# Fifteen pairs of transposed session inputs in free tiles, one store of h per step, action rows loaded for two steps

## The chip, the cores and the metric

One Trainium2 chip, one NeuronCore. The metric is the device time of one launch in microseconds; of several runs the median counts. The engines are named as the profile names them: PE (matrix products), DVE (vector), ACT (activation functions), POOL (here it mostly issues indirect gathers), SP (it issues the plain transfers). A DMA engine is one of the sixteen that move the core's data.

## The reference

A batch of 1024 rows goes through a recommender. What bears on the change is the session part, with T = 30 time steps:

```python
sess = jnp.concatenate([emb_item[past_interactions_sess], emb_act[past_actions_sess]], axis=2)
sess = _bigru_layer(sess, gru_wih0, gru_whh0, gru_bih0, gru_bhh0)
sess = _bigru_layer(sess, gru_wih1, gru_whh1, gru_bih1, gru_bhh1)
pooled_sess = jnp.max(sess, axis=1)
```

A layer runs a GRU forward and another backward over the steps (h = (1 - z) n + z h) and joins the two outputs. Beside it, ten past items are gathered and pooled by a maximum (`pooled`), five single features are gathered (`e_item`, `e_last`, `e_lci`, `e_city`, `e_cp`), four small ones are looked up, products and sums are formed, and all of it passes batch norm, a dense layer of 1852 outputs with ReLU, a second batch norm, a dense layer of 256 outputs and a last product with a sigmoid. An id beyond its table is taken as the last row of the table; most id inputs are drawn up to about 500,000, the item table has 62,500 rows.

## The kernel before

The batch lies on the free axis, 1024 wide, in two chunks of 512 (`c` = 0, 1). The program is written out by hand for each engine, with semaphores; nothing is scheduled by a tool. A step `S` of layer 0 runs the forward direction at time S and the backward one at time 29 - S together, so step S needs x of times S and 29 - S: the pair `j`. Steps S and 29 - S need the same pair, with its two tiles in opposite order.

**Gathers.** POOL (the line of `gather` is L391) issues 240 indirect gathers of 128 rows for the 15 pairs, 16 to a pair, into a ring of two pairs (`ring`). PE transposes a quarter of a pair at a time into PSUM (`transpose_quarter`, L477, semaphore `s_t`), ACT copies it out (`evacuate`, L707, `s_ev`). Steps 0 to 13 run while pairs 1 to 14 arrive; from step 15 on no new pair is needed. After the pairs POOL gathers past column 0, waits until all pairs are transposed (`s_t`), and gathers past columns 1 to 9 (into the same ring, four slots) and the five features (into `E`, slots 0 to 4), column and feature in turn. DVE takes the running maximum over a column in `past_max(k)` (L975).

**Where x goes.** Pairs 6 to 14 are kept in free tiles (`kept`). Pairs 0 to 5 go through the two tiles `xe`; ACT stores them to DRAM (`store_pair`, L711 and L712, tensor `session_x_T`) and waits for such a store before it writes the tile again (`s_xd`). In steps 15 to 20 SP loads them back (`load_x`, L294 and L295) for steps 24 to 29.

**A step.** PE multiplies x (`x_product`, L492 to L506), then h (`h_product`, L518 and L527); ACT forms the gates r, z (L716 to L720) and n (L729); DVE does the rest (`head` L949, `cell` L955 to L967). L967 writes the new h into one of two tiles `h[:, 0/1]`, so it must wait until the store of h of two steps earlier has landed (`s_hs`, one per tile and chunk). SP stores each chunk as soon as it is there: `store_h`, L312 and L314, for the two directions, to `layer_h_T`. SP also loads the action ids of one step, for both directions, four steps ahead (`load_actions`, L300 and L301), which DVE compares into a one-hot operand (`build_onehot`, L942). Everything that SP issues goes through one queue in order.

**After layer 0.** PE transposes the five gathered features and the pooled column (`FEATURES`, L584; the pooled one is the sixth group, L589 makes the rest), but only once all five features are gathered and both chunks of the last h are there. Layer 1 then reads h back from `layer_h_T` (`load1`, L305 and L306), and the dense layers follow (L619 and on). The tile `other` (continuous features, neighbour prices) is filled at the start: DVE clears it (L893), SP loads it (L340 to L344), ACT squares 20 of its rows (L736).

Of the kernel before, what the change touches and what calls it, by code (L numbers as in the profile page):

```python
# [13 lines left out]
P = 128  # L14
H = 64
# [7 lines left out]
KEPT = 6  # L23
FROM_DRAM = T - KEPT
LOOP = 4
NPAST = 10
STATS_END = T // 2 + 7
# [6 lines left out]
SMALL = T + 4  # L34
# [19 lines left out]
def rec_kernel(nc, d, out):  # L54

    xT_dram = nc.dram_tensor("session_x_T", (T, P, B), F32, kind="Internal").ap()
# [4 lines left out]
    with ctx:  # L61
# [54 lines left out]
        with ExitStack() as gru:  # L116
# [5 lines left out]
            gb("unused", [P, 12 * P])  # L122
# [3 lines left out]
            work = gb("work", [P, 14 * B])  # L126

# [22 lines left out]
        kept = {8: (0, 1), 9: (2, 3), 10: (4, 5), 11: (7, 8), 12: (12, 13)}  # L150
        kept = {j: [XH[:, k, :] for k in tiles] for j, tiles in kept.items()}
        kept[6], kept[7] = [[xs[:, par, f, :] for f in range(2)] for par in range(2)]
        kept[13], kept[14] = xe_of[1], xe_of[0]

        def pair_x(j):

            return kept[j] if j >= KEPT else xe_of[j % 2]

        def step_x(S):

            j = T - 1 - S
            return pair_x(S if S < PAIRS else (j if j >= KEPT else PAIRS - 1 - (S - FROM_DRAM)))

# [16 lines left out]
        feat_rows = XH[:, 6, 0:B // 2].bitcast(BF16)  # L180
# [26 lines left out]
        s_xd = [sem(f"pair_x_stored{i}") for i in range(2)]  # L207
        s_xs = [sem(f"step_x_loaded{i}") for i in range(2)]
        s_xback = [sem(f"stored_x_back{i}") for i in range(KEPT)]
        s_ar = [sem(f"step_actions_loaded{i}") for i in range(4)]  # L210
# [6 lines left out]
        s_hs = [[sem(f"h{i}_stored{c}") for c in range(C)] for i in range(2)]  # L217
# [51 lines left out]
        def _(sp):  # L269
# [21 lines left out]
            def load_x(S):  # L291

                x = step_x(S)
                sp.dma_start(x[0], xT_dram[S]).then_inc(s_xback[S - FROM_DRAM], 16)  # L294
                sp.dma_start(x[1], xT_dram[T - 1 - S]).then_inc(s_xback[S - FROM_DRAM], 16)  # L295

            def load_actions(S):

                slot = S % 4
                sp.dma_start(act_rows[0:32, slot, :], small_dram[S].partition_broadcast(32)).then_inc(s_ar[slot], 16)  # L300
                sp.dma_start(act_rows[64:96, slot, :], small_dram[T - 1 - S].partition_broadcast(32))\  # L301
                    .then_inc(s_ar[slot], 16)
# [5 lines left out]
            def store_h(S, to):  # L308
                for c in range(C):

                    sp.wait_ge(s_h, 2 * S + c + 3)
                    sp.dma_start(h0_dram[S, 0:H, c * CW:(c + 1) * CW], h[0:H, to, c, :])\  # L312
                        .then_inc(s_hs[1 - to][c], 16)
                    sp.dma_start(h0_dram[T - 1 - S, H:P, c * CW:(c + 1) * CW], h[H:P, to, c, :])\  # L314
                        .then_inc(s_hs[1 - to][c], 16)

            sp.wait_ge(s_small, 16)
            for S in range(2):
                load_actions(S)
# [8 lines left out]
            for S in range(2, 4):  # L328
                load_actions(S)
# [5 lines left out]
            for k in range(NS):  # L335
                sp.dma_start(feat_rows[32 * k:32 * k + 32, :], small_dram[T + k].partition_broadcast(32))\
                    .then_inc(s_frow, 16)

            sp.wait_ge(s_c2, 1)
# [5 lines left out]
            sp.dma_start(w2r[:, 2], d["w2"][:, MT]).then_inc(s_w2[2], 16)  # L345
            for S in range(T):
                if S + 4 < T:
                    sp.wait_ge(s_oh, S + 1)
                    load_actions(S + 4)
                store_h(S, (S + 1) % 2)  # L350
# [919 lines left out]
```

## Time and profile before

| | us |
|---|---|
| median of 3 runs | 1203.54 (1201.84 to 1208.61) |
| the profiled execution | 1215.17 |
| its span | 1213.4 |
| PE busy | 997.8 |
| DVE busy | 680.1 |
| POOL busy | 465.5 |
| ACT busy | 447.4 |

The profiled execution is one run, 1% above the median; the stretches below are taken from it. Its time line has four parts: the pairs arrive and steps 0 to 13 run with them (to 340 us), steps 14 to 29 of layer 0 (to 560 us), layer 1 (575 to 890 us), the dense layers (from 890 us).

### The profile page before, as it was taken

To read this page: it belongs to the slowest core of one execution; us is meant where nothing else is said; L and a number is where in the kernel's file an instruction comes from. 1 tells how busy PE (TensorE), PEld (TensorE's weight loads), DVE (VectorE), ACT (ScalarE), POOL (GpSimd) and SP (SyncE) were. 2 spreads that over 40 slices of the span, in tenths; PEclk is the share of its full clock that TensorE was granted. 3 is DMA by queue.
4 is the path that set the end of the run, shared out by engine and by line. 5 is a ranking of instruction groups with operands and counts; after the bars stand their busy time and mean duration, and the time that the engine had idled before them with its cause. 6 is when DMAs were issued, how large, how long until landed. Compare 5 with 4: busy or idle time off the path is not lost.

```text
span 1213.4 us, 14318 instructions
## 1 busy us (share of the span) xinstructions
PE 997.8 (82%) x4955; PEld 443.7 (37%) x4970; DVE 680.1 (56%) x1105; ACT 447.4 (37%) x644; POOL 465.5 (38%) x414
## 2 busy tenths in 40 slices
PE   1676777877599645898679998799979999999996
PEld 0222222222122111224122222122247777777774
DVE  4133233442357323676999999998866434434342
ACT  0333233442344312354345565355652121212122
POOL 6777777777557776201950007910000000000000
PEclk9898888988899877899889999999989999999998
DMA  5999999999999999523113332133401212121110
GB/s 94 110 135 119 91 129 109 84 96 66 63 84 160 109 165 124 95 55 104 70 70 108 135 104 104 70 104 110 172 33 37 74 37 73 37 73 45 65 42 0
DMA packets 44984, 107.96 MB, mean 89 GB/s; under 512 B 13382, under 2 KB 16514, under 8 KB 44936
## 3 DMA queue, kind: packets, MB, share of 16 engines
q0 software_dynamic: 11520, 23.62, 30.7%
q1 hardware_dynamic: 31688, 77.40, 19.4%
q10 hardware_dynamic: 1728, 6.29, 1.3%
q8 instruction: 32, 0.52, 0.2%
q14 instruction: 16, 0.13, 0.0%
HBM read 85.05 MB, written 22.09 MB: 88 GB/s over the span
## 4 chain that ended last, share of the span: by engine, by line
PE 43%; POOL 14%; DVE 13%; DMA 12%; issue 11%; SPq 6%; ACT 1%; DVEq 1%; ACTq 0%
PE ps L619 19%; POOL work L391 14%; DMA work<-in_emb_item,ids_ok 9%; PE ps L492 6%; PE ps L649 4%; PE ps L518 3%; PE ps L527 3%; DMA layer_h_T<-h 3%; DVE work L962 3%; PE ps L496 3%; DVE work L957 3%; DVE work L949 2%; DVE XH L1016 2%; SPq L312 2%; DVE st L1030 2%
## 5 line engine op out<-in xcount | busy, mean ns | idle before, releaser
L391 POOL DMA_INDIRECT work<-in_emb_item,ids_ok x312 | 308.8, 990 | 139.5 <-issue 93.0
L518 PE MATMUL ps<-h,wh 64*64 64x512 f32 x960 | 142.9, 647 | 75.2 <-DVE h L967 75.2
L492 PE MATMUL ps<-work,wx 128*64 128x512 f32 x736 | 200.7, 671 | 1.6 <-ACT XH L786 1.6
L949 DVE SCALAR_TENSOR_TENSOR work<-ps,bhh,XH 128x512 f32<-128x512 f32 x60 | 45.0, 750 | 170.8 <-PE ps L527 111.1
L619 PE MATMUL ps<-x_hi,w_lo 128*128 128x512 f32 x330 | 131.6, 399 | 1.7 <-DVE w_lo L1073 1.7
L527 PE MATMUL ps<-h,wh 64*64 64x512 f32 x480 | 131.8, 628 | 0.0
L619 PE MATMUL ps<-x_hi,w_hi 128*128 128x512 f32 x330 | 129.3, 392 | 0.0
L619 PE MATMUL ps<-x_lo,w_hi 128*128 128x512 f32 x330 | 129.1, 391 | 0.0
L477 PE MATMUL ps<-ident,work 128*128 128x128 f32 x240 | 45.4, 319 | 97.3 <-DMA work<-in_emb_item,ids_ok 73.7
L496 PE MATMUL ps<-work,wx 128*64 128x512 f32 x368 | 99.4, 620 | 0.0
L492 PEld LDWEIGHTS ps<-work,wx 128*64 128x64 f32 x736 | 48.9, 149 | 131.6 <-issue 129.6
L846 ACT ACTIVATE h<-ps,b 128x512 f32<-128x512 f32 x30 | 20.5, 687 | 185.3 <-PE ps L625 150.7
L955 DVE TENSOR_TENSOR work<-work,ps 128x512 f32<-128x512 f32 x120 | 82.3, 686 | 3.8
L729 ACT ACTIVATE work<-work,bih 128x512 f32<-128x512 f32 x60 | 43.4, 723 | 109.7 <-DVE work L955 109.6
L518 PEld LDWEIGHTS ps<-h,wh 64*64 64x64 f32 x960 | 31.4, 137 | 135.8 <-DVE h L967 99.3
L967 DVE TENSOR_TENSOR h<-work,XH 128x512 f32<-128x512 f32 x60 | 41.6, 693 | 69.9 <-DMA layer_h_T<-h 68.2
L477 PEld LDWEIGHTS ps<-ident,work 128*128 128x128 f32 x240 | 29.0, 157 | 137.9 <-DMA work<-in_emb_item,ids_ok 97.9
L962 DVE SCALAR_TENSOR_TENSOR XH<-XH 128x512 f32<-128x512 f32 x60 | 41.5, 691 | 66.0 <-ACT XH L729 65.9
L729 ACT ACTIVATE XH<-work,bih 128x512 f32<-128x512 f32 x60 | 43.1, 718 | 93.7 <-DVE work L955 93.6
L707 ACT ACTIVATE work<-ps 128x512 f32<-128x512 f32 x40 | 23.9, 598 | 123.3 <-PE ps L477 104.5
L1080 DVE BATCH_NORM_STATS2 st<-h 128x6 f32<-128x512 f32 x30 | 20.7, 692 | 86.8 <-ACT h L846 85.1
L619 PEld LDWEIGHTS ps<-x_hi,w_lo 128*128 128x128 f32 x330 | 62.4, 189 | 18.4 <-issue 3.6
(158 smaller groups left out, 1503.1 us busy)
## 6 DMA issues: line engine op xcount, KB each, us to landing
work<-layer_h_T SPq DMA_DIRECT2D x60, 512.0 KB, 3.9
layer_h_T<-h SPq DMA_DIRECT2D x120, 128.0 KB, 16.3
w1r<-in_w SPq DMA_DIRECT2D x16, 960.0 KB, 4.9
session_x_T<-work ACTq DMA_DIRECT2D x12, 512.0 KB, 20.9
work<-in_emb_item,ids_ok POOLq DMA_INDIRECT x312, 13.2
XH<-session_x_T SPq DMA_DIRECT2D x8, 512.0 KB, 28.6
act_rows<-small_ids SPq DMA_DIRECT2D x60, 64.0 KB, 13.5
w2r<-in_w SPq DMA_DIRECT2D x17, 128.0 KB, 2.1
```

Source lines behind the costliest of these rows:

```text
L391: pool.indirect_dma_start(dst, None, table, bass.IndirectOffsetOnAxis(ap=idx.bitcast(U32), axis=0)).then_inc(done, 16)
L477: last = nc.tensor.transpose(ps_t[:, k * P:(k + 1) * P], ring[:, par, f, 4 * half + k, :], ident[:])
L492: nc.tensor.matmul(ps_rz[bank][rows, c, :], wx[l][:, f, gate, :], x[f][:, cols], start=True, stop=False, skip_group_check=True)
L496: last = nc.tensor.matmul(ps_xn[f * H:(f + 1) * H, c, :], wx[l][:, f, 2, :], x[f][:, cols], start=True, stop=(l == 1), skip_group_check=True)
L518: last = nc.tensor.matmul(ps_rz[bank][rows, c, :], wh[l][f * H:(f + 1) * H, 0, gate * H:(gate + 1) * H], h[f * H:(f + 1) * H, old, c, :], ...
L527: last = nc.tensor.matmul(ps_hn(c, own)[rows, :], wh[l][rows, 1, rows], h[rows, old, c, :], start=True, stop=True, skip_group_check=True)
L619: nc.tensor.matmul(bank, w[:, par, k, :], x[:, k, cols], start=(k == 0 and w is w_lo), stop=False, skip_group_check=True)
L649: last = nc.tensor.matmul(ps[:, 2 * m2 + half, :], w[:, m2 * P:(m2 + 1) * P], x[:, half * CW:(half + 1) * CW], start=(start and w is w2_lo ...
L729: nc.scalar.activation(n[l][:, c, :], t_buf[:, c, :], ACT.Tanh, bias=bih[:, l, 2:3]).then_inc(s_n, 1)
L949: V.scalar_tensor_tensor(t_buf[:, c, :], ps_hn(c, own), bhh[:, l, 2:3], r[l][:, c, :], ALU.add, ALU.mult)\
L955: V.tensor_tensor(t_buf[:, c, :], t_buf[:, c, :], ps_xn[:, c, :], ALU.add).then_inc(s_t2, 1)
L962: V.scalar_tensor_tensor(n[l][:, c, :], z[l][:, c, :], 1.0, n[l][:, c, :], ALU.subtract, ALU.mult)\
```

## The change

- Each of the 15 pairs gets two tiles of its own (`pair_tiles`): unused space, `other`, a part of the `w1` buffers, feature tiles that are empty until later, `xs`, `xe`, and slots 0 to 3 of `E` for pairs 11 and 12. `session_x_T`, `store_pair`, `load_x` and their waits are gone. The loop of the first four steps on ACT is written out.
- `store_h` waits for both chunks and stores 64 x 1024 for each direction in one transfer: two transfers a step instead of four, of twice the size. `s_hs` is one semaphore per tile; both chunks of `cell` wait for the whole store.
- `load_actions` loads two steps at once. The small tensor in DRAM holds the action rows a second time in reversed order, so that the backward direction's two rows lie in a row too.
- Since pairs 11 and 12 (steps 18 and 17) lie in `E`, the first feature gather waits until step 18 has multiplied its x (`s_px`). POOL's order is now: past columns 1, 2, 3, that wait, then feature and column in turn, ending with columns 8 and 9. `past_max(k)` for k = 1 to 7 stands after steps 16, 17, 18, 21, 23, 25, 27 (before: 15, 17, 19, 21, 23, 25, 27).
- `other` is pair 1's tile until step 28, so it is cleared by DVE after the features, loaded by SP between the first and the second load of layer 1, and squared by ACT in the middle of layer 1, after the square roots.

```diff
+PAST_AT = (16, 17, 18, 21, 23, 25, 27)
...
+        pair_tiles = ((spare[:, 0:B], last_tile[:]), (xt[13], other[:]), (w1_tiles[0], w1_tiles[1]), (w1_tiles[2], xt[14]),
+                      (xt[0], xt[1]), (xt[2], xt[3]), (xs[:, 0, 0, :], xs[:, 0, 1, :]), (xs[:, 1, 0, :], xs[:, 1, 1, :]),
+                      (xt[4], xt[5]), (xt[6], xt[7]), (xt[8], xt[12]), (e_tiles[0], e_tiles[1]),
+                      (e_tiles[2], e_tiles[3]), xe_of[0], xe_of[1])
...
             def store_h(S, to):
-                for c in range(C):
-
-                    sp.wait_ge(s_h, 2 * S + c + 3)
-                    sp.dma_start(h0_dram[S, 0:H, c * CW:(c + 1) * CW], h[0:H, to, c, :])\
-                        .then_inc(s_hs[1 - to][c], 16)
...
+
+                sp.wait_ge(s_h, 2 * S + 4)
+                sp.dma_start(h0_dram[S, 0:H, :], h[0:H, to].rearrange("p c b -> p (c b)")).then_inc(s_hs[1 - to], 16)
+                sp.dma_start(h0_dram[T - 1 - S, H:P, :], h[H:P, to].rearrange("p c b -> p (c b)"))\
+                    .then_inc(s_hs[1 - to], 16)
...
             for S in range(T):
-                if S + 4 < T:
-                    sp.wait_ge(s_oh, S + 1)
-                    load_actions(S + 4)
+                if S % 2 and S + 3 < T:
+                    sp.wait_ge(s_oh, S + 1)
+                    load_actions(S + 3)
                 store_h(S, (S + 1) % 2)
-                if S == PAIRS:
-                    for i in range(2):
-                        sp.wait_ge(s_xd[i], 32 * (KEPT // 2) + 1)
-                if PAIRS <= S < PAIRS + KEPT:
-                    load_x(S - PAIRS + FROM_DRAM)
...
+            for k in range(1, 4):
+                past_column(k)
+            pool.wait_ge(s_px, 2 + 2 * (PAIRS + 4))
+            feature(G_ITEM, "emb_item")
+            past_column(4)
+            feature(G_LAST, "emb_item")
...
-                if S >= FROM_DRAM:
-                    pe.wait_ge(s_xback[S - FROM_DRAM], 32)
...
-            def store_pair(j, par):
-                act.wait_ge(s_ev, j * 4 + 5)
-                act.dma_start(xT_dram[j], xe[:, par, 0, :]).then_inc(s_xd[par], 16)
-                act.dma_start(xT_dram[T - 1 - j], xe[:, par, 1, :]).then_inc(s_xd[par], 16)
...
                 if w_store is not None:
-                    dve.wait_ge(s_hs[old][c], w_store)
+                    dve.wait_ge(s_hs[old], w_store)
...
+            V.memset(other[:], 0.0).then_inc(s_c2, 1)
```

How the order of the instructions changes is seen at two places. The first is SP's queue in steps 16 and 17 of layer 0. Before (`layer_h_T<-h` are the stores of h, `session_x_T` the loads of stored pairs, `act_rows` the action ids):

```order
L294 DMA work<-session_x_T 128x1024
L295 DMA work<-session_x_T 128x1024
L300 DMA act_rows<-small_ids 32x1024
L301 DMA act_rows<-small_ids 32x1024
L312 DMA layer_h_T<-h 64x512
L314 DMA layer_h_T<-h 64x512
L312 DMA layer_h_T<-h 64x512
L314 DMA layer_h_T<-h 64x512
```

And now, two steps of it:

```order
L289 DMA act_rows<-small_ids 32x2048
L291 DMA act_rows<-small_ids 32x2048
L301 DMA layer_h_T<-h 64x1024
L302 DMA layer_h_T<-h 64x1024
L301 DMA layer_h_T<-h 64x1024
L302 DMA layer_h_T<-h 64x1024
```

The eight transfers of each of the steps 15 to 20 have become six in two steps, and the second chunk's h releases both stores.

The second place is POOL behind the pairs, first before (`work` is the ring that past columns go to, `E` holds features; x8 is one column or one feature):

```order
L391 DMA E<-in_emb_item,ids_ok 128x128 x8
L391 DMA work<-in_emb_item,ids_ok 128x128 [waits quarter_transposed]
L391 DMA work<-in_emb_item,ids_ok 128x128 x7
L391 DMA E<-in_emb_item,ids_ok 128x128 x8
L391 DMA work<-in_emb_item,ids_ok 128x128 x8
L391 DMA E<-in_emb_item,ids_ok 128x128 x8
L391 DMA work<-in_emb_item,ids_ok 128x128 x8
```

And now, up to the second feature:

```order
L375 DMA E<-in_emb_item,ids_ok 128x128 x8
L375 DMA work<-in_emb_item,ids_ok 128x128 [waits quarter_transposed]
L375 DMA work<-in_emb_item,ids_ok 128x128 x23
L375 DMA E<-in_emb_item,ids_ok 128x128 [waits input_products_done]
L375 DMA E<-in_emb_item,ids_ok 128x128 x7
L375 DMA work<-in_emb_item,ids_ok 128x128 x8
L375 DMA E<-in_emb_item,ids_ok 128x128 x8
```

Three columns now stand together ahead of the new wait (`input_products_done` is `s_px`), and 88 gathers, that is five features and columns 4 to 9, stand behind it.

## Rows read from the trace of the kernel before

**Rows 1.** The page: span, and mean busy share of the DMA engines in 40 slices.

```profile
span 1213.4 us, 14318 instructions
...
DMA  5999999999999999523113332133401212121110
```

**Rows 2.** The page: DMA queues with packets, MB and share (q0 gathers, q10 ACT's).

```profile
q0 software_dynamic: 11520, 23.62, 30.7%
q1 hardware_dynamic: 31688, 77.40, 19.4%
q10 hardware_dynamic: 1728, 6.29, 1.3%
```

**Rows 3.** Waits: engine, line, waited for, total us, times, longest.

```profile
DVE h L967 <- DMA layer_h_T<-h: 68.2, 9, 18.7
```

**Rows 4.** POOL in order of time: start, duration, then idle before and its releaser.

```profile
312.55 0.94 POOL L391 DMA_INDIRECT work<-in_emb_item,ids_ok  x1 [0.30 <-issue]
...
340.67 0.94 POOL L391 DMA_INDIRECT work<-in_emb_item,ids_ok  x1 [16.67 <-PE ps L477]
...
478.01 0.95 POOL L391 DMA_INDIRECT work<-in_emb_item,ids_ok  x1 [0.30 <-issue]
502.92 0.95 POOL L391 DMA_INDIRECT work<-in_emb_item,ids_ok  x1 [23.97 <-DVE E L975]
```

**Rows 5.** The chain in order of time: start, length, what.

```profile
312.55 27.15 DMA work<-in_emb_item,ids_ok
```

**Rows 6.** Stretches: busy by engine, granted PE clock, DMA share, GB/s.

```profile
260.00:300.00 40.00, 27.72 (x129) 9.00 (x126) 14.28 (x22) 13.72 (x22) 30.55 (x32) 0.84 0.94 68
340.00:370.00 30.00, 27.66 (x168) 8.38 (x168) 18.41 (x28) 15.20 (x23) 22.90 (x22) 1.00 0.96 88
430.00:460.00 30.00, 15.11 (x70) 4.13 (x72) 10.04 (x16) 6.70 (x10) 22.99 (x24) 0.67 0.94 187
```

**Rows 7.** DVE in order of time: writes of h (L967) and past_max (L975).

```profile
350.44 0.69 DVE L967 TENSOR_TENSOR h<-work,XH 128x512 f32<-128x512 f32 x1
...
504.88 0.69 DVE L967 TENSOR_TENSOR h<-work,XH 128x512 f32<-128x512 f32 x1
...
552.20 1.22 DVE L975 TENSOR_TENSOR E<-E,work 128x1024 f32<-128x1024 f32 x1
555.61 0.69 DVE L967 TENSOR_TENSOR h<-work,XH 128x512 f32<-128x512 f32 x1
559.59 0.69 DVE L967 TENSOR_TENSOR h<-work,XH 128x512 f32<-128x512 f32 x1
```

**Rows 8.** PE in order of time: the transposes of the features.

```profile
560.43 6.87 PE L584 MATMUL ps<-ident,E 128*128 128x128 f32 x48 [4.02 <-DVE h L967]
```

**Rows 9.** The page: transfers, KB each, median us from issue to landing.

```profile
work<-layer_h_T SPq DMA_DIRECT2D x60, 512.0 KB, 3.9
layer_h_T<-h SPq DMA_DIRECT2D x120, 128.0 KB, 16.3
...
session_x_T<-work ACTq DMA_DIRECT2D x12, 512.0 KB, 20.9
work<-in_emb_item,ids_ok POOLq DMA_INDIRECT x312, 13.2
XH<-session_x_T SPq DMA_DIRECT2D x8, 512.0 KB, 28.6
```

**Rows 10.** Line L314 from 162 to 175 us: landing of that stretch.

```profile
DMA to landing us min/median/max: 28.2/28.2/28.2
```

**Rows 11.** Line L314 from 357 to 368 us: landing of that stretch.

```profile
DMA to landing us min/median/max: 18.3/18.3/18.3
```

**Rows 12.** Line L314 from 496 to 499 us: landing of that stretch.

```profile
DMA to landing us min/median/max: 3.2/3.2/3.2
```

**Rows 13.** SP in order of time: first and last of the five loads L340 to L344.

```profile
37.72 0.36 SPq L340 DMA_DIRECT2D other<-in_cont_T  x1
...
39.55 1.05 SPq L344 DMA_DIRECT2D bout<-in_bout  x1
```

**Rows 14.** Instructions on the tile other: count, ns min/median/max, first and last start.

```profile
L893 DVE MEMSET other<- x1: 912/912/912, 7.6 to 7.6; 128x1024 f32 x1
...
L736 ACT ACTIVATE other<-other x1: 1055/1055/1055, 47.2 to 47.2; 20x1024 f32<-20x1024 f32 x1
```

More of the change, by code:

```diff
@@ L216, in rec_kernel @@
                                       sem("h_new"))
-        s_hs = [[sem(f"h{i}_stored{c}") for c in range(C)] for i in range(2)]
+        s_hs = [sem(f"h{i}_stored") for i in range(2)]
         s_max = sem("session_max")
@@ L327, in _ @@
                         .then_inc(s_parts, 16)
-            for S in range(2, 4):
-                load_actions(S)
+            load_actions(2)
             sp.wait_ge(s_embp, 1)
@@ L409, in past_column, with feature @@
                     gather(ring[:, k % 4 // 2, k % 2, b, :], col(T + k)[:, b:b + 1], d["emb_item"], s_fring[k % 4])
-            at = T + NPAST
-            for k, (slot, table) in enumerate(((G_ITEM, "emb_item"), (G_LAST, "emb_item"), (G_LCI, "emb_item"),
-                                               (G_CITY, "emb_city"), (G_CP, "emb_cp"))):
-                past_column(k + 1)
+            def feature(slot, table):
                 for b in range(BT):
-                    gather(E[:, slot, b, :], col(at + slot)[:, b:b + 1], d[table], s_fgath)
-            for k in range(6, NPAST):
+                    gather(E[:, slot, b, :], col(T + NPAST + slot)[:, b:b + 1], d[table], s_fgath)
+            for k in range(1, 4):
[4 more added lines that the diff above has]
+            feature(G_LAST, "emb_item")
+            past_column(5)
+            feature(G_LCI, "emb_item")
+            past_column(6)
+            feature(G_CITY, "emb_city")
+            past_column(7)
+            feature(G_CP, "emb_cp")
+            for k in range(8, NPAST):
                 past_column(k)
@@ L733, in _, with step_and_evacuations @@
                 evacuate(0, q, pair_x(0))
-            act.wait_ge(s_oth, 80)
-            nc.scalar.activation(other[R_CONT2:R_CONT2 + N_CONT, :], other[R_CONT2:R_CONT2 + N_CONT, :],
-                                 ACT.Square).then_inc(s_c2, 1)
-            def step_and_evacuations(S, u, x, x_next, w_stored=None, store=True):
+            def step_and_evacuations(S):
+                x, x_next = pair_x(S), pair_x(S + 1)
+                if S == 2:
+                    act.wait_ge(s_embt, 16 * NS)
                 evacuate(S, 3, x)
-                if store:
-                    store_pair(S, u)
                 gates(0, 0, S * 2)
-                if w_stored is not None:
-                    act.wait_ge(s_xd[1 - u], w_stored)
                 evacuate(S + 1, 0, x_next)
@@ L751, in step_and_evacuations @@
                 new(0, 1, S * 2 + 1)
[L753 to L758 removed]
+            for S in range(OWN):
+                step_and_evacuations(S)
             evacuate(OWN, 3, pair_x(OWN))
@@ L793, in _ @@
             nc.scalar.activation(tmp[:, 0:NG], tmp[:, 0:NG], ACT.Sqrt).then_inc(s_sqrt, 1)
+            act.wait_ge(s_oth, 80)
+            nc.scalar.activation(other[R_CONT2:R_CONT2 + N_CONT, :], other[R_CONT2:R_CONT2 + N_CONT, :],
+                                 ACT.Square).then_inc(s_c2, 1)
             nc.scalar.activation(prime[:, 15:16], ones[0:1, :], ACT.Sigmoid)
@@ L892, in _ @@
             V.memset(emb_n[:], 0.0)
-            V.memset(other[:], 0.0).then_inc(s_c2, 1)
             V.memset(ones[:], 1.0)
@@ L1006, in _ @@
                     .then_inc(s_fe[1], 1)
-            for c in range(C):
-                for i in range(2):
-                    dve.wait_ge(s_hs[i][c], 16 * T + 1)
+            V.memset(other[:], 0.0).then_inc(s_c2, 1)
+            for i in range(2):
+                dve.wait_ge(s_hs[i], 16 * T + 1)
             V.memset(h[:, 0], 0.0).then_inc(s_h, 2)
```

90 lines of the change are left out of this document (34 added, 56 removed).

## Prediction

> **What bounds the kernel now.** I read the page first. The DMA line is at 9 tenths from about 30 to 480 us and low after it [rows 1]: the first two parts of the time line live on transfers, layer 1 and the dense layers do not. The change touches only the first two parts, up to the point where PE transposes the features, at 560.43 us [rows 8]. So the question is when that moment comes.
>
> First part. POOL issues the last of the pairs' 240 gathers at 312.55 [rows 4]: 1.30 us each from the start of the span, about the 1.33 us that it keeps later (below), so POOL is hardly held up. What runs late is the landing, 27.15 us after that issue [rows 5]. At 340.67 POOL wakes because the last quarter of pair 14 is transposed [rows 4]. I count from this moment, T0 = 340.67.
>
> Second part. From T0 the features start 219.8 us later. Step 14 writes its second chunk of h at 350.44 [rows 7]. Late in the part, with nothing in the way, step 24 writes its first chunk at 504.88 and step 29 at 555.61 [rows 7]: 50.73 us for five steps, **10.15 us a step**, past_max included. Fifteen steps from step 14 to 29 would need 152.2 us; they take 559.59 - 350.44 = 209.2. So 57 us are stalls. The waits say where: DVE's write of h waits 68.2 us in nine places for the landing of a store of h [rows 3]. (Some of these stalls overlap other slack, so 68 and 57 agree.) The stores are slow because they share SP's queue and the DMA engines with the gathers and with the loads of x, which take 28.6 us to land [rows 9]. The reader should see that the stall is one of DMA, not of an engine.
>
> POOL also stops from 478.96 to 502.92 for past_max [rows 4]; that follows from the late steps and holds nobody yet.
>
> **The change, part by part.**
>
> *x stays on chip.* Twelve stores by ACT and twelve loads by SP go, 6.3 MB each way. The queue of the stores had 1.3% of sixteen engines' span, 15.8 us of every engine [rows 2], all of it in steps 0 to 5, inside the first part. Does T0 move? Upper bound: by the whole 15.8 us. Lower bound: nothing, for the landing of gathers does not follow the traffic. From 260 to 300 us, with no x moving at all, the DMA share is 0.94 at only 68 GB/s; from 340 to 370 it is 0.96 at 88, and from 430 to 460, with loads of x, 0.94 at 187 GB/s [rows 6]. Gathers seem slow by themselves in the first two. (My conjecture: ids beyond the table all become its last row, L880 to L888, so most rows of most columns are one and the same address; columns drawn within the table are quick.) I take 5 us, nearer to nothing. The Trainium skill (DMA: Bandwidth & Descriptors, section Queues, rings and completion order) says that each DMA engine takes the queues that have work in turn, a packet at a time. By that rule each freed turn goes to a gather, T0 would come the full 15.8 us earlier and the total would be some 11 us below my forecast; the three stretches above speak against the full amount, so I don't use it.
>
> *The loads of x in steps 15 to 20 go, four stores become two, four action loads in two steps become two.* SP issues 3 transfers a step in place of 8, later 6. The bytes of h and actions stay. This takes the stalls of the second part, if the store still lands in time. There is a price: the store now starts only after the second chunk, and the first chunk of two steps later, which overwrites the tile, waits for it: 1.5 steps, 15.2 us, where it was two steps, 20.3. If a landing takes L, two steps last at least L plus half a step, so a step lasts (L + 5.07) / 2 where that is over 10.15. Queued behind the waiting L967 on DVE are the head of the other chunk and the next cell, and for these wait PE, ACT, SP's store and, through step 18, POOL. Bounds for L: 3.2 us with the gathers over [rows 12], 28.2 in the first part under full load [rows 10]. The stretch that is most like the new one (gathers running, steps of 10 us) had 18.3 [rows 11], with 20 rows of 2 KB a step per engine; now there are 10 of 4 KB. The median over all stores is 16.3 [rows 9]. I take 16.3: a step of 10.7 us, 0.55 us lost in each while gathers land.
>
> *Past columns and features.* The new wait of POOL: step 18's last x product ends about half a step before its last h, at 350.44 + 4 x 10.15 - 5.07 = 385.97. POOL has by then long issued columns 1 to 3 (24 x 1.33 us after T0 = 372.7), so it idles 13 us. Its pace: from 340.67 to 478.01 it issues 104 gathers, 103 intervals of **1.333 us** [rows 4]. 88 gathers stand behind the wait. The last of column 8 is the 80th: 385.97 + 79 x 1.333 = 491.3, landing 13.2 later [rows 9], 504.5. The last of column 9: 502.0, landed at 515.2.
>
> Who waits: past_max of columns 4 to 7 stands after steps 21, 23, 25, 27, and by the same pace the columns land at or a few us before these points (column 4 at 419 against 423, column 7 at 483 against 484). past_max of column 8, between the last two chunks of step 28 and 29, would be reached at about 493 and waits until 504.5. From its start to the first transpose of a feature it took 552.20 to 560.43, 8.2 us [rows 7, 8]. So the features start at 512.7. Column 9 is needed only by the sixth group, 5/6 of 6.87 us later at 518.4, and its maximum (1.22 us) is done at 516.4: no wait there.
>
> *Two chains then meet.* The recurrence alone: 350.44 + 15 x 10.15 + 0.84 (from the last h to the transposes, 559.59 to 560.43) = 503.5, and with 13 steps losing 0.55, 510.7. The gathers: 512.7, plus 3 x 0.55 as step 18 is itself late: 514.4. The gathers decide; what was a wait for stores becomes a wait for columns. Less 5 us for T0: **509.4 in place of 560.4, 51 us gained.**
>
> *Small edits.* The early square of `other` on ACT and its clear go from the start; they were covered by the first gathers. In layer 1 the square (1.06 us [rows 14]) stands on ACT between two activations of the chain: 0 to 1.06 us, I take 1. The clear (0.91 us) runs while PE multiplies x; uncovered it costs 0.91. The loads L340 to L344 now stand between the first and the second load of layer 1: 0.9 for the clear, 2.9 from 37.72 to 40.60 [rows 13], some 0.7 for the two issues and 3.9 to land [rows 9], 8.4 us, against a step of layer 1 of 10.5 us (315 us by 30): covered; without that cover at most 2.9. ACT's wait for the small tables at step 2 and the wider small tensor are hidden by the gathers (POOL's pace sets the part). Layer 1 and the dense layers run as before.
>
> **Sum.** 51 - 1 = 50 us of the profiled execution, 1215.17 to 1165. That execution is 1.0% above the median, and I carry the difference over as it is: 1203.54 - 50 = **1153.5**, say 1154.
>
> **Rivals.**
>
> 1. *The store of h remains the bound, less sharply.* With L = 18.3 to 22 a step lasts 11.7 to 13.5 us; over the 13 steps that see gathers that is 20 to 44 us on the recurrence: 518 to 542 for the features after the 5 us, so 17 to 41 us gained net of 1: 1162 to 1186. For it: 18.3 was measured in the most similar stretch, and the new store is one burst in place of two. Against: half as many transfers ahead of it.
> 2. *Slower than before.* The same wait decides if L is so long that 13 steps lose the 57 us of stalls: 4.4 us each, a step of 14.5, L = 24 us. At the 28.2 us that the first part showed [rows 10], a step is 16.6 us, 84 us are lost, and the features start at 583: with the 1 us some 23 us slower, 1227. Against: all loads of x are gone, and POOL idles 13 us in between, so the queue empties.
> 3. *Everything lands earlier.* Without x traffic the pairs land the full 15.8 us earlier and the columns with the short lag of an empty queue, so that only the recurrence counts: 503.5 less 5 to 16, a gain of 61 to 72 net: 1131 to 1142.
> 4. *The stalls come from the gathers alone* and the loads of x were a bystander: then nothing measurable happens. Against it: no wait for a store is in rows of steps 24 and on, but those have few gathers, so I can't exclude it.
>
> **How the numbers follow.** Forecast (1143 to 1162) 0.50; rival 1, on to 1197, 0.28; rival 3 0.13; rival 4 0.04; rival 2 0.05. One run to another of this kernel differs by about 0.5%, so that is the limit of what can be told from no change. Faster: 0.50 + 0.28 + 0.13 = 0.91; same 0.04; slower 0.05. The range takes in the forecast, most of rival 3 and the better two thirds of rival 1: 1136 to 1182.
>
> **What would show it.** Right: the features start near 510 on the time line; steps 14 to 17 at 10 to 11 us; POOL idles about 13 us behind column 3, waiting for a PE product; L967's wait for stores falls from 68 us to under 15; the longest wait of past_max is at column 8, about 10 us, and it is the last thing that holds the recurrence; the pairs end some 5 us before 340. Wrong: waits of several us at every first chunk of a step from 16 on (rival 1 or 2), no wait at column 8 (rival 3), or a second step of layer 1 that waits for its load.

## The result, and the profile after

The changed kernel takes **1155.32 us** (median of 4 runs, 1155.07 to 1155.87) against 1202.84 us for the kernel before on the same chip (1201.84 to 1208.61): a ratio of 0.959, 95% interval 0.956 to 0.962. Forecast were 1154 us, 1136 to 1182. The profiled execution took 1155.07 us. In what follows, lines of code carry the numbers of the changed kernel: L375 gathers (L391 before), L471 transposes (L477), L486 to L500 multiply x, L946 writes h (L967), L954 is `past_max` (L975), L576 transposes the features (L584).

The page, with the lines that answer to [rows 1, 2]:

```profile
span 1153.1 us, 14120 instructions
...
DMA  5999997789996799862233322233302121212110
...
q0 software_dynamic: 11520, 23.62, 31.8%
q1 hardware_dynamic: 23852, 71.28, 17.8%
```

ACT's queue is gone and SP's moves 6.1 MB less. Before, the DMA line stood at 9 from its second slice to its sixteenth; now it dips to 6 and 7 between. The gathers' packets and bytes are the same to the last digit, and their share of the engines nearly so.

PE in order of time, the moment on which the forecast was built, against 560.43 [rows 8]:

```profile
500.35 6.74 PE L576 MATMUL ps<-ident,E 128*128 128x128 f32 x48 [9.75 <-DVE h L946]
```

The features start 60.1 us earlier. From there to the end of the span it takes 652.75 us, and took 652.97: layer 1 and the dense layers take as long as before with the small edits in them, to within what two executions of the kernel before differ by there (652.97 and, in the first experiment, 655.31).

POOL in order of time, against [rows 4]:

```profile
320.85 0.94 POOL L375 DMA_INDIRECT E<-in_emb_item,ids_ok  x1 [0.31 <-issue]
330.75 0.94 POOL L375 DMA_INDIRECT work<-in_emb_item,ids_ok  x1 [8.96 <-PE ps L471]
...
362.82 0.94 POOL L375 DMA_INDIRECT work<-in_emb_item,ids_ok  x1 [0.30 <-issue]
375.85 1.44 POOL L375 DMA_INDIRECT E<-in_emb_item,ids_ok  x1 [12.09 <-PE ps L500]
...
496.03 1.32 POOL L375 DMA_INDIRECT work<-in_emb_item,ids_ok  x1 [0.31 <-issue]
```

The last quarter of pair 14 is transposed at 330.75, 9.9 us earlier than at 340.67. After three columns POOL idles 12.09 us for step 18's x product, then issues 88 gathers without a pause (the last at 496.03: 120.18 us by 87, 1.381 us each).

The waits of DVE, against 68.2 us in nine places for the store of h [rows 3]:

```profile
DVE E L954 <- DMA work<-in_emb_item,ids_ok: 10.3, 3, 6.0
DVE h L946 <- DMA layer_h_T<-h: 6.7, 2, 5.0
```

And DVE in order of time, to see where these five waits stand (the figure in brackets is the idle time ahead of the row):

```profile
340.52 0.69 DVE L946 TENSOR_TENSOR h<-work,XH 128x512 f32<-128x512 f32 x1
...
440.36 0.69 DVE L946 TENSOR_TENSOR h<-work,XH 128x512 f32<-128x512 f32 x1
450.44 0.69 DVE L946 TENSOR_TENSOR h<-work,XH 128x512 f32<-128x512 f32 x1 [5.05 <-DMA layer_h_T<-h]
454.10 0.69 DVE L946 TENSOR_TENSOR h<-work,XH 128x512 f32<-128x512 f32 x1
457.56 1.23 DVE L954 TENSOR_TENSOR E<-E,work 128x1024 f32<-128x1024 f32 x1 [2.10 <-DMA work<-in_emb_item,ids_ok]
462.58 0.69 DVE L946 TENSOR_TENSOR h<-work,XH 128x512 f32<-128x512 f32 x1 [1.60 <-DMA layer_h_T<-h]
...
492.43 1.22 DVE L954 TENSOR_TENSOR E<-E,work 128x1024 f32<-128x1024 f32 x1 [5.95 <-DMA work<-in_emb_item,ids_ok]
...
499.51 0.69 DVE L946 TENSOR_TENSOR h<-work,XH 128x512 f32<-128x512 f32 x1
502.47 1.23 DVE L954 TENSOR_TENSOR E<-E,work 128x1024 f32<-128x1024 f32 x1 [2.27 <-DMA work<-in_emb_item,ids_ok]
```

340.52 and 440.36 are the second chunks of steps 14 and 24: ten steps in 99.84 us, so 9.98 us each, without one stall. What sets this pace is PE: from 345 to 375 us it is busy for 30.00 of 30.00 us, at a granted clock of 1.00 (full, 2.4 GHz; the row stands with the pause of POOL below), and the first products of each chunk's x follow at even distance:

```profile
432.11 1.94 PE L486 MATMUL ps<-XH,wx 128*64 128x512 f32 x8
437.10 1.94 PE L486 MATMUL ps<-XH,wx 128*64 128x512 f32 x8
442.09 1.94 PE L486 MATMUL ps<-XH,wx 128*64 128x512 f32 x8
```

A chunk takes 4.99 us of PE, and after a stall of DVE two writes of h stand as close as 3.66 us (450.44 and 454.10): PE has meanwhile gone ahead with the next x, so part of a stall is caught up.

Now the books can be closed in one line. Fifteen steps at PE's pace are 149.8 us. From step 14's last h to step 29's it took 559.59 - 350.44 = 209.2 us before [rows 7], 59.4 lost; it now takes 499.51 - 340.52 = 159.0, 9.2 lost. **60.1 us = 9.9 in the first part (350.44 to 340.52) + 50.2 of stalls in the second.**

That is more than the 47.5 us between the two medians, and the first experiment says why.

### The profile page after: what moved, and what is told of

Same layout as the page of the kernel before. It is cut to its first block, busy times and chain, and to the rows that moved or that the text cites. A ratio compares the mean times of both kernels' runs of the same rounds, so it can differ in the third digit from the quotient of the medians.

```text
span 1153.1 us, 14120 instructions
## 1 busy us (share of the span) xinstructions
PE 983.8 (85%) x4955; PEld 442.2 (38%) x4970; DVE 680.4 (59%) x1101; ACT 446.4 (39%) x644; POOL 469.3 (41%) x414
## 3 DMA queue, kind: packets, MB, share of 16 engines
q0 software_dynamic: 11520, 23.62, 31.8%
## 4 chain that ended last, share of the span: by engine, by line
PE 41%; POOL 24%; issue 14%; DVE 13%; DMA 5%; ACT 1%; DVEq 1%; ACTq 0%
POOL work L375 20%; PE ps L611 20%; PE ps L486 5%; DMA work<-in_emb_item,ids_ok 5%; POOL E L375 4%; PE ps L641 4%; DVE work L941 3%; PE ps L512 3%; DVE work L928 3%; DVE work L936 3%; PE ps L490 2%; PE ps L521 2%; DVE XH L994 2%; DVE st L1008 2%; PE ps L617 2%
## 5 line engine op out<-in xcount | busy, mean ns | idle before, releaser
L375 POOL DMA_INDIRECT work<-in_emb_item,ids_ok x312 | 310.5, 995 | 108.1 <-issue 93.6
L512 PE MATMUL ps<-h,wh 64*64 64x512 f32 x960 | 137.4, 620 | 33.4 <-DVE h L946 33.4
L486 PE MATMUL ps<-work,wx 128*64 128x512 f32 x608 | 157.5, 641 | 1.6 <-DVE XH L983 1.6
L521 PE MATMUL ps<-h,wh 64*64 64x512 f32 x480 | 125.1, 599 | 0.0
L471 PE MATMUL ps<-ident,work 128*128 128x128 f32 x240 | 46.9, 327 | 86.8 <-DMA work<-in_emb_item,ids_ok 73.5
L828 ACT ACTIVATE h<-ps,b 128x512 f32<-128x512 f32 x30 | 20.5, 687 | 185.2 <-PE ps L617 150.7
L486 PEld LDWEIGHTS ps<-work,wx 128*64 128x64 f32 x608 | 38.9, 143 | 108.6 <-issue 105.8
L490 PE MATMUL ps<-work,wx 128*64 128x512 f32 x304 | 80.3, 607 | 0.0
L471 PEld LDWEIGHTS ps<-ident,work 128*128 128x128 f32 x240 | 29.9, 161 | 126.3 <-DMA work<-in_emb_item,ids_ok 100.6
L611 PEld LDWEIGHTS ps<-x_hi,w_hi 128*128 128x128 f32 x330 | 62.4, 189 | 13.4
L611 PEld LDWEIGHTS ps<-x_lo,w_hi 128*128 128x128 f32 x330 | 62.4, 189 | 12.6
L486 PE MATMUL ps<-XH,wx 128*64 128x512 f32 x192 | 64.7, 706 | 0.0
```

The lines of the kernel that those rows point to most:

```text
L375: pool.indirect_dma_start(dst, None, table, bass.IndirectOffsetOnAxis(ap=idx.bitcast(U32), axis=0)).then_inc(done, 16)
L471: last = nc.tensor.transpose(ps_t[:, k * P:(k + 1) * P], ring[:, par, f, 4 * half + k, :], ident[:])
L486: nc.tensor.matmul(ps_rz[bank][rows, c, :], wx[l][:, f, gate, :], x[f][:, cols], start=True, stop=False, skip_group_check=True)
L490: last = nc.tensor.matmul(ps_xn[f * H:(f + 1) * H, c, :], wx[l][:, f, 2, :], x[f][:, cols], start=True, stop=(l == 1), skip_group_check=True)
L512: last = nc.tensor.matmul(ps_rz[bank][rows, c, :], wh[l][f * H:(f + 1) * H, 0, gate * H:(gate + 1) * H], h[f * H:(f + 1) * H, old, c, :], ...
L521: last = nc.tensor.matmul(ps_hn(c, own)[rows, :], wh[l][rows, 1, rows], h[rows, old, c, :], start=True, stop=True, skip_group_check=True)
```

## The experiments

Beside the experiments the kernel before took 1201.63 to 1218.85 us in 44 executions, with medians of 1209.44 to 1211.81 us, so the medians of 1203.54 and 1202.84 us further up, of three and four executions, lie in the lower part of its scatter, and the 1215.17 us of the first profile within it. So an experiment is compared through its ratio to before or, where the kernels are close, through the features' start in its own trace.

**The kernel before, profiled again.** No edit.

> The kernel before, unchanged, profiled once more. The changed kernel moved the start of the feature transposes from 560.4 to 500.4 us (60 us), yet the median fell by only 47.5 us. Theory A: the profiled execution of before had about 12 us of stalls more than an ordinary one, all of them in steps 14 to 29; then this execution takes about 1203 us and its features start near 548. Theory B: the 12 us were spread over the whole execution (layer 1 and the dense layers too); then the features start at 554 or later in a run of about 1203 us.

1203.1 us. Its wait for stores, DVE's writes of h of steps 14 and 29, and the features:

```profile
DVE h L967 <- DMA layer_h_T<-h: 55.6, 8, 18.3
```

```profile
349.42 0.69 DVE L967 TENSOR_TENSOR h<-work,XH 128x512 f32<-128x512 f32 x1
...
545.15 0.69 DVE L967 TENSOR_TENSOR h<-work,XH 128x512 f32<-128x512 f32 x1
```

```profile
545.99 8.12 PE L584 MATMUL ps<-ident,E 128*128 128x128 f32 x48 [4.03 <-DVE h L967]
```

195.7 us for the fifteen steps, 45.9 lost in place of 59.4. The two profiled executions differ by 12.1 us: this one ends the first part 1.0 us earlier, loses 13.4 us less in the fifteen steps and takes 2.3 us more from the features on. So the excess of the first lay in stalls for stores of h, in just the stretch that the change mends. Against this execution the features come 45.6 us earlier, and the times differ by 48.

**x stays, everything else as before.** Stores chunk by chunk and action rows step by step again: six transfers a step, not three.

```diff
-                sp.wait_ge(s_h, 2 * S + 4)
-                sp.dma_start(h0_dram[S, 0:H, :], h[0:H, to].rearrange("p c b -> p (c b)")).then_inc(s_hs[1 - to], 16)
...
+                for c in range(C):
+                    sp.wait_ge(s_h, 2 * S + c + 3)
+                    sp.dma_start(h0_dram[S, 0:H, c * CW:(c + 1) * CW], h[0:H, to, c, :])\
...
-                if S % 2 and S + 3 < T:
+                if S + 4 < T:
```

> The changed kernel, but h is stored chunk by chunk again (four transfers a step) and the action rows step by step (two a step): SP issues six transfers a step, against three. Theory A (the loads and stores of x made the stalls, the number of small transfers matters little): at most 10 us of the 47 are lost, 1155 to 1166, waits of the write of h under 20 us. Theory B (the number of transfers in SP's queue made them): the waits come back to 35 us or more in steps 18 to 24 and the time is 1175 to 1200.

1155.68 us (1154.77 to 1156.86); the features start at 499.97, the store waits sum to 6.9 us in five places. This is the changed kernel's time to within its noise: the larger and fewer transfers are worth nothing measurable here, and the whole gain lies in the rest of the change, that is x that stays and, with it, POOL's new order and the small edits.

**The other half alone.** The kernel before, x stored and loaded as it was, with the merged stores and the two-step action rows (the same diff in the other direction).

> The kernel before with the other half of the change alone: one store of h per step and direction, action rows for two steps at once; x still goes to DRAM and back, POOL's order is that of before. Theory A (the loads of x make the stalls): they stay, and the shorter slack of the store (1.5 steps for 2) adds to them: 1195 to 1215. Theory B (the number of transfers): most of the gain is here, 1160 to 1180.

1206.0 us (1198.71 to 1214.9 in 10 runs), a ratio of 0.996 (0.992 to 0.9995). The waits of DVE in its profile:

```profile
DVE h L966 <- DMA layer_h_T<-h: 36.5, 9, 11.5
DVE onehot L941 <- DMA act_rows<-small_ids: 30.4, 3, 13.6
```

The reader should add the two rows: 66.9 us, as many as the 68.2 before, in executions of the same length (1214.9 us, the slowest of these ten, and 1215.17). The waits for stores are half as long, and the action rows, which were never waited for, now are: two steps are fetched at once, three steps ahead in place of four, in the same late queue. The stall has changed its name.

**Gathers that don't repeat a row, after and before.** The ids are multiplied by 0.125 ahead of the upper limit, so that most fall within the table in place of at its last row. The lower limit is left out, and the output is that of other ids; counts and bytes are the same.

```diff
-                last = V.tensor_scalar(ids_ok[:, a:b], ids_neg[:, a:b], 0.0, float(v - 1), ALU.max, ALU.min)
+                last = V.tensor_scalar(ids_ok[:, a:b], ids_neg[:, a:b], 0.125, float(v - 1), ALU.mult, ALU.min)
```

> The changed kernel, with every gathered id multiplied by 0.125 before its upper limit is applied, so that the ids spread over the table where seven of eight used to be set to its last row (the output is that of other ids; instructions and bytes are the same). Theory A (gathers are slow because they read one and the same row): the median landing of a gather falls from 8 to about 5 us, the pairs are transposed about 10 us earlier, the waits for columns and stores go: features near 482 to 490, 1135 to 1147 us. Theory B (the rate is set by the number of rows, whichever they are): landing and time stay within 3 us of the changed kernel, 1152 to 1158.

> The kernel before, with ids spread over the table as in the run on the changed kernel (times 0.125 ahead of the upper limit; the output is that of other ids). Theory A (x traffic hurts only where it meets gathers of one row): the waits for stores of h vanish, the features start near 480, and the time is within 10 us of the 1133.5 us of the changed kernel with spread ids. Theory B (the loads of x fill SP's queue by themselves): the waits for stores stay above 25 us and the time is 1155 or more.

After the change 1133.55 us (1132.1 to 1136.0), before it 1136.43 (1136.09 to 1136.99). Windows (us, busy by engine, granted PE clock, DMA share, GB/s) of the changed kernel, then of the same with spread ids, then of the kernel before with spread ids:

```profile
0.00:330.00 330.00, 225.70 (x1098) 76.90 (x1099) 115.73 (x198) 111.17 (x173) 241.63 (x252) 0.87 0.86 83
330.00:500.00 170.00, 157.44 (x946) 47.41 (x945) 123.25 (x185) 88.77 (x129) 120.99 (x112) 0.98 0.85 104
```

```profile
0.00:330.00 330.00, 232.30 (x1208) 80.61 (x1210) 127.94 (x217) 122.03 (x189) 247.58 (x259) 0.92 0.32 89
330.00:500.00 170.00, 161.08 (x958) 53.64 (x956) 125.19 (x179) 86.88 (x125) 123.92 (x111) 0.96 0.39 111
```

```profile
0.00:330.00 330.00, 234.58 (x1202) 80.35 (x1202) 127.69 (x220) 121.65 (x188) 248.08 (x258) 0.90 0.38 108
330.00:500.00 170.00, 158.40 (x948) 53.46 (x948) 123.12 (x178) 86.71 (x125) 121.26 (x111) 0.98 0.50 146
```

The second last number is the one to read: as many GB/s, and the DMA engines are busy for 0.32 in place of 0.86 of the time. The queue of the gathers alone, with spread ids, against 31.8% for the same packets and bytes in the changed kernel:

```profile
q0 software_dynamic: 11520, 23.62, 7.2%
```

The landing of a gather, in the page of the changed kernel and of its version with spread ids:

```profile
work<-in_emb_item,ids_ok POOLq DMA_INDIRECT x312, 8.3
act_rows<-small_ids SPq DMA_DIRECT2D x30, 128.0 KB, 9.4
```

```profile
layer_h_T<-h SPq DMA_DIRECT2D x60, 256.0 KB, 3.3
work<-in_emb_item,ids_ok POOLq DMA_INDIRECT x312, 2.5
```

With spread ids neither kernel waits for a store of h, and the whole change is worth some 3 us in place of 47. The landing fell further than either theory had it (about 5 us, or no change). That the gathers are slow because they mostly read one row, a conjecture in the prediction, is shown.

**The stores of x put back, then the loads too.** First ACT stores pairs 0 to 5, from the tiles in which they stay; the copies are not used. Then SP also loads them back, in steps 15 to 20, into the same tiles, and PE waits for that.

```diff
+            def store_pair(j):
+                act.wait_ge(s_ev, j * 4 + 5)
+                act.dma_start(xT_dram[j], pair_x(j)[0]).then_inc(s_xd, 16)
+                act.dma_start(xT_dram[T - 1 - j], pair_x(j)[1]).then_inc(s_xd, 16)
```

```diff
+                if PAIRS <= S < PAIRS + 6:
+                    j = PAIRS + 5 - S
+                    sp.dma_start(pair_x(j)[0], xT_dram[j]).then_inc(s_xback[j], 16)
+                    sp.dma_start(pair_x(j)[1], xT_dram[T - 1 - j]).then_inc(s_xback[j], 16)
...
+                if T - 1 - S < 6:
+                    pe.wait_ge(s_xback[T - 1 - S], 32)
```

> The changed kernel, with the twelve stores of pairs 0 to 5 to DRAM put back on ACT, and no load: the stored copies are not used. Theory A (stores of x delay the pairs, loads of x delay the steps): POOL's wake-up behind the pairs moves from 331 back to 337 to 340 us, the steps after it stay at 10 us, and the time rises by 6 to 9 us to 1161 to 1164. Theory B (the stores are hidden by POOL's pace): no change, 1154 to 1157.

> The changed kernel, with the stores of pairs 0 to 5 put back and, in steps 15 to 20, the twelve loads as well, each into the pair's own tiles; POOL's order, the merged stores of h and the action rows for two steps stay. Theory A (the loads make the stalls): waits of the write of h of 25 us or more in steps 18 to 24, 1185 to 1205 us. Theory B (the new order of POOL's gathers saved the time): under 1175 us.

With the stores 1164.73 us (1164.37 to 1166.25), with the loads too 1185.22 (1180.21 to 1186.61). POOL's waking in the first, and its ACT queue:

```profile
338.89 0.94 POOL L379 DMA_INDIRECT work<-in_emb_item,ids_ok  x1 [14.95 <-PE ps L475]
```

```profile
q10 hardware_dynamic: 1728, 6.29, 1.3%
```

The stores cost 9.4 us: the first part ends 8.1 us later (330.75 to 338.89) and the features start 6.9 us later (507.23); the remaining 2.4 us lie behind them, where the instructions are the same. The loads cost 20.5 us more, as stalls of the second part (the features start at 528.24); the waits of DVE with both:

```profile
DVE h L964 <- DMA layer_h_T<-h: 21.6, 4, 9.7
DVE onehot L939 <- DMA act_rows<-small_ids: 12.4, 1, 12.4
```

Together 29.9 of the 50.7 us between the changed kernel and the one with only the merged transfers (1206.0). The other 20.8 us lie between this kernel and that one, whose waits sum to 34.0 and 66.9 us. The profiled execution of the second, 1214.9 us, is 8.9 us above its median, so part of the difference in waits is its own. The first part is not the place: POOL wakes at 340.27 in this kernel and at 338.80 in that one. They differ further in POOL's order (with its 12 us pause) and in where x is kept; which of these is worth how much was not separated and stays open.

**POOL's pause taken away.** The tiles of pairs 11 and 12 and of 13 and 14 exchange places, so that the first feature gather waits for step 16, not 18, and POOL never idles there.

```diff
-                      (xt[4], xt[5]), (xt[6], xt[7]), (xt[8], xt[12]), (e_tiles[0], e_tiles[1]),
-                      (e_tiles[2], e_tiles[3]), xe_of[0], xe_of[1])
+                      (xt[4], xt[5]), (xt[6], xt[7]), (xt[8], xt[12]), xe_of[0], xe_of[1],
+                      (e_tiles[0], e_tiles[1]), (e_tiles[2], e_tiles[3]))
...
-            pool.wait_ge(s_px, 2 + 2 * (PAIRS + 4))
+            pool.wait_ge(s_px, 2 + 2 * (PAIRS + 2))
```

> The changed kernel, with the tiles of pairs 11, 12 and 13, 14 swapped, so that the slots of E are free after step 16 and not after step 18; POOL waits for that step. Theory A (POOL's gathers are the longer chain): its 12 us of idling go, the waits of past_max for columns (10 us) go with it, and the features start 5 to 8 us earlier: 1147 to 1151. Theory B (the recurrence is as long, with stores of h that land later when gathers never pause): waits for stores grow by as much, 1153 to 1157.

1158.26 us (1154.88 to 1160.42): no gain, much as the second theory said (1153 to 1157). No column is waited for any more, and the waits for stores have taken their place:

```profile
DVE h L946 <- DMA layer_h_T<-h: 19.2, 4, 7.2
```

Two windows of the changed kernel show what the pause does (granted clock, DMA share and GB/s last); it lies in the first:

```profile
345.00:375.00 30.00, 30.00 (x186) 9.10 (x188) 22.59 (x34) 16.00 (x24) 14.80 (x14) 1.00 0.69 131
430.00:460.00 30.00, 27.35 (x168) 8.01 (x162) 19.43 (x30) 13.62 (x20) 23.30 (x23) 1.00 0.98 116
```

Around POOL's pause the DMA engines are at 0.69, where without the pause they are at 0.90 in the same 30 us (125 GB/s); after 60 us of gathers they are at 0.98, and there stand the only two waits for stores (450.44, 462.58). That waiting transfers catch up in the pause is read from this and from the longer waits without it; the queue itself was not measured.

**A third tile for h.** The second tile of pair 14 is free after step 15; from step 16 on (18 where tiles are exchanged) h goes round three tiles, so that a store has a step more to land. Alone, with the exchanged tiles, and with these and the action rows loaded step by step again.

```diff
+        h_of = [h[:, 0], h[:, 1], xe[:, 1, 1, :].rearrange("p (c b) -> p c b", c=C)]
+
+        def h_tile(S):
+
+            return (S + 1) % 2 if S < 16 else (2, 1, 0)[(S - 16) % 3]
...
-                V.tensor_tensor(h[:, 1 - old, c, :], zh[:, c, :], n[l][:, c, :], ALU.subtract).then_inc(s_h, 1)
+                V.tensor_tensor(h_of[new][:, c, :], zh[:, c, :], n[l][:, c, :], ALU.subtract).then_inc(s_h, 1)
```

> The change, with a third tile for h from step 16 on (the second tile of pair 14, free after step 15), so that a write of h waits for the store of three steps before and not of two. POOL's order and its pause for step 18's product stay. Theory A (late in layer 0 the gathers set the end, and the store waits only take up time that the columns would cost anyway): the 6.7 us of store waits vanish, the waits for columns 6, 8 and 9 (10.3 us in the changed kernel) grow by as much, the features start at 499 to 501 and the time stays at 1154 to 1156. Rival B (the store waits were on the path that sets the end): the features start at 493 to 495 and the time is 1148 to 1150.

> The same third tile for h (here from step 18 on), and the tiles of pairs 11 and 12 exchanged with those of pairs 13 and 14, so that POOL waits for step 16's product and does not pause. Theory A (with swapped tiles alone the stores of h became late behind gathers that never pause: 19.2 us of store waits and none for columns; a third tile gives each store ten us more): no store waits, no column waits over 2 us, features at 486 to 491, time 1141 to 1147, faster than the change. Rival B (queue and memory are full without the pause, so that stores are late by more than ten us more, or the columns come late again): features at 498 to 503, time 1153 to 1158. Rival C (the pause is worth its cost): slower than the change with only the tile added.

> The kernel with the third tile for h and the exchanged tiles, with the action rows loaded a step at a time again, as the kernel before does, so that a load goes out four steps ahead of its use and not three. Theory A (the one wait of 4.2 us that was left in that kernel, for action rows issued some 22 us earlier, is a lead too short behind the stores in SP's queue): that wait is gone, the features start at 488 to 490 and the time is 1147 to 1150. Rival B (the queue is late by whatever it is asked, since the gathers hold the memory): one wait or two of 2 to 5 us for action rows or for a store show up elsewhere, the features start at 492 to 496 and the time is 1150 to 1155.

| third tile | median, us | ratio to before | features start |
|---|---|---|---|
| alone | 1155.95 | 0.956 (0.953 to 0.959) | 499.00 |
| and tiles exchanged | 1151.94 | 0.953 (0.950 to 0.956) | 493.25 |
| and action rows by the step | 1148.46 | 0.948 (0.944 to 0.951) | 492.70 |

Alone it gives nothing, as the theory said by which the gathers set the end: no wait for a store is left, and the columns are waited for as long as ever (10.3 us in the changed kernel; the theory had this grow by the 6.7 us of the stores, which it does not).

```profile
DVE E L966 <- DMA work<-in_emb_item,ids_ok: 10.7, 3, 4.0
```

With the tiles exchanged the gathers end earlier and no store is waited for. The time, 1151.94, and the start of the features, 493.25, lie between the two theories (1141 to 1147 and 486 to 491, or 1153 to 1158 and 498 to 503). One wait of size is left, for action rows:

```profile
448.54 0.49 DVE L932 TENSOR_SCALAR onehot<-act_rows,cmp_act 128x1024 bf16<-128x1024 bf16 x1 [4.16 <-DMA act_rows<-small_ids]
```

With a load per step, sent a step earlier, this wait is gone too. DVE's waits on DMA in layer 0 of the last kernel, and its h of steps 14 and 29:

```profile
DVE h L959 <- DMA layer_h_T<-h: 1.8, 1, 1.8
DVE E L967 <- DMA work<-in_emb_item,ids_ok: 0.8, 1, 0.8
```

```profile
341.97 0.69 DVE L959 TENSOR_TENSOR h<-work,XH 128x512 f32<-128x512 f32 x1
...
491.87 0.69 DVE L959 TENSOR_TENSOR h<-work,XH 128x512 f32<-128x512 f32 x1
```

149.9 us for the fifteen steps, PE's own 149.8: in this stretch no stall is left that is not caught up. Of the two theories on this run the one held by which the wait is a lead too short (the wait is gone, and 1148.46 is in its range), but its start of the features (488 to 490) was too early, and 492.70 lies in the rival's (492 to 496). From step 14's second h to the features it takes 150.7 us in place of 152.7, so the wait of 4.2 us had cost 2.0, the rest having been caught up; and this execution reached that h 1.4 us later (341.97 against 340.55). The last kernel beats both that were given, by 6.9 us the changed one (ratios of 0.948 and 0.959, whose intervals lie apart). That the edit of the action rows by itself gives 3.5 us is not shown: the intervals of the last two rows of the table overlap.

## Why the prediction was right, and where it was wrong

The time, 1154 against 1155.32, is right by luck: two errors of opposite sign of some 10 us each. The mechanism was right in its main line (stores of h late behind a full queue, mended by the x that no longer moves; then the gathers decide). Of the mending the experiments tie some 30 of 51 us to the stores and loads of x; the other 21 stay open. Four sizes were off, and one step failed.

- *The first part, T0 5 us earlier.* It came 9.9 us earlier, between the bounds (0 and 15.8) but further up than I put it. The stores put back alone move it by 8.1 us. By that experiment half of the queue's 15.8 us came back. The rule of the Trainium skill (DMA: Bandwidth & Descriptors, section Queues, rings and completion order), that each DMA engine takes its queues in turn by the packet, taken as in the prediction, would have made it 15.8, an estimate 5.9 too high, where my value was 4.9 too low.
- *A step of 10.15 us.* 9.98 was measured, and what sets it is PE, 4.99 us a chunk; I had called it the recurrence's own and had not asked which engine it was.
- *0.55 us lost in every step with a landing of 16.3 us.* Not so. The first ten steps lost nothing, so their stores landed within the 15 us (one and a half steps) that the merge leaves; then two were late. Step 25's first chunk (450.44) waits for step 23's store, sent at about 431, so that one took some 19 us, and step 26's first chunk (462.58) for step 24's, sent at about 441, some 21. Rival 1 happened, but in two steps of fifteen. An even L was the wrong picture: the share of the DMA engines rises from 0.75 (376 to 400 us) over 0.94 to 0.98 (430 to 460) after POOL's pause, and the late stores come at the end of that.
- *POOL idles 13 us behind column 3, then the gathers decide.* 12.1 us, and they do: with the store waits removed by a third tile the time stays. The wake follows T0 by 45.10 us (45.3 forecast).
- *Column 8 is waited for by some 11 us.* 5.95, and 2.10 and 2.27 for columns 6 and 9, which I had as in time (the last of them behind the features' start, where it holds nobody up). The landing of a gather was 8.3 us at the median, not the 13.2 that I carried over from before: the change that takes traffic away also went with a shorter landing, which I had allowed for the stores and not for the gathers. For column 8 that made 504.5 + 1.65 - 5 = 501.2 into 492.4: 5.1 us from the earlier wake, 5.7 or a little more from the landing, 1.65 from the steps that weren't slower, less 3.8 for a pace of 1.381 us in place of 1.333 over 79 gathers. From there to the features 7.9 us (8.2 forecast). So they start at 500.35, 9 us ahead of the 509.4 on record.
- *The small edits, 1 us.* Nothing that can be told from the scatter: layer 1 and all behind take 652.75 us, where two executions of the kernel before took 652.97 and 655.31, and the loads of `other` between the first two of layer 1 hold nobody up.
- **The step that failed: "That execution is 1.0% above the median, and I carry the difference over as it is."** The difference was not spread over the program; against a second execution, of 1203.1 us, it was 13.5 us more of the stalls that the change removes (59.4 lost in that execution, 45.9 in the other). A profile of 1215 should have been set against the median's 1203.5 by taking the excess off the stall: the gain would have been some 38 us in place of 50 before the other corrections. The 11.6 us of this error hide the 9 of the gathers and the 1 of the small edits. The base was luck as well: 1203.54 us came from three executions, and on the medians of 1209 to 1212 that the kernel before had later, the same 50 us would have given 1159 to 1162, while the changed kernel's time hardly moves (1155.07 to 1155.87).
- *The merged transfers* were costed as neutral to good (fewer transfers ahead of the store). Alone they shorten the waits for stores by half and put as many on the action rows.

Rival 3 (everything earlier) would have needed the store waits and the column waits both gone; the last kernel above is what that looks like (its features start at 492.70, which is 10.8 us before the 503.5 of the recurrence alone, where that rival had 5 to 16). Rivals 2 and 4 fell, the latter with a grain of truth: where the gathers read spread rows, the loads of x make no store wait.

## What to carry to other kernels

A profiled execution that is longer than the median is not longer everywhere: look which wait is longer in it before any difference to the median is carried through a sum, and profile the kernel before twice if it scatters. When a queue is late, list all that ride in it, since the wait moves to whatever has the shortest lead (here stores, then action rows, then columns), and a further buffer pays only when the transfers that come last are moved as well. And ask of a repeated step which engine fills it: in the second part fifteen steps at PE's pace were the floor that none of these edits could pass, and the distance to it the whole gain that was to be had there.

## What the runs showed of the hardware

Gathers that mostly read one row over and over hold the DMA engines: the packets of their queue take 31.8% of the engines' span, and the same number of packets and bytes from spread rows 7.2%. All queues together, the engines are busy for 0.86 of the first 330 us at 83 GB/s, and with spread rows 0.32 at 89 GB/s; a gather lands in 2.5 us, not 8.3. It costs the changed kernel 22 us (1155.32 to 1133.55) and the kernel before some 75 (1211.24 to 1136.43), more than the 47.5 of the change studied here. Where rows out of range are clamped to one row, that row is worth a thought.

A pause of the gathers of 12 us is not lost time for the others: in the 30 us around it the engines are at 0.69, where without it they are at 0.90, and without it the stores of h were waited for 19.2 us in place of 6.7.
